# Output projection of a two-direction Mamba block: from pieces between the scans, copied out by ScalarE, to one block ahead of the scans, copied out by VectorE

**Profiler page.** The page is one execution under the profiler, slowest core; times in us unless marked ns, Lnnn a source line. Parts: engine busy times, 40 slices in busy tenths (PEclk is TensorE's granted clock), DMA queues, the critical chain, the costliest instruction groups (busy, mean ns, idle before and its releaser), DMA issues. The chain is left out here.

```text
span 6620.6 us, 36000 instructions; the slowest of 8 cores (6595.0 to 6620.6 us)
## 1 busy us (share of the span) xinstructions
PE 2764.2 (42%) x7908; PEld 933.5 (14%) x8066; DVE 4697.4 (71%) x5351; ACT 2117.7 (32%) x3486; POOL 449.4 (7%) x782
## 2 busy tenths in 40 slices
PE   2053333433343333333344444444444444334588
PEld 1010011100110011111111111111111111111233
DVE  3327888588858885788848884888678885887012
ACT  3013334233333333333323333333333343333000
POOL 0100000000000000000000000000000000000111
PEclk9965555655565556655576666666766666556799
DMA  5521111111111111111131111111111111000533
GB/s 192 150 46 46 22 22 24 47 23 22 24 44 26 23 23 44 24 22 26 24 73 35 34 32 47 35 32 35 50 31 32 36 30 47 20 23 23 136 98 108
DMA packets 149844, 303.29 MB, mean 46 GB/s; under 512 B 53360, under 2 KB 70400, under 8 KB 146560
## 3 DMA queue, kind: packets, MB, share of 16 engines
q0 software_dynamic: 85936, 241.80, 15.7%
q1 hardware_dynamic: 63696, 59.18, 2.9%
HBM read 331.35 MB, written 50.59 MB: 58 GB/s over the span
## 5 line engine op out<-in xcount | busy, mean ns | idle before, releaser
L732 ACT ACTIVATE dA_sl<-delta_sb,A_sb 128x512 bf16<-128x512 bf16 x2048 | 1308.7, 710 | 2378.1 <-DVE h_sl L784 1953.3
L799 PE MATMUL py<-h_sl,ident 128*128 128x512 bf16 x2015 | 903.1, 596 | 2743.6 <-DVE h_sl L784 2154.5
L758 DVE TENSOR_TENSOR_SCAN h_sl<-dA_sl,hcar,dBu_sb 128x512 bf16<-128x512 bf16 x1024 | 1231.3, 1264 | 27.7 <-DVE dBu_sb L747 1.4
L765 DVE TENSOR_TENSOR_SCAN h_sl<-dA_sl,hcar,dBu_sb 128x512 bf16<-128x512 bf16 x1024 | 1231.3, 1263 | 27.4 <-DVE dBu_sb L747 0.9
L747 DVE TENSOR_TENSOR dBu_sb<-du_sb,B_bc 128x2048 bf16<-128x2048 bf16 x512 | 625.0, 1221 | 359.3 <-ACT dA_sl L732 293.8
L799 PEld LDWEIGHTS py<-h_sl,ident 128*128 128x128 bf16 x2048 | 231.8, 127 | 3355.4 <-issue 3340.8
L535 PE MATMUL pdb<-xn_cm,wslot 128*128 128x512 bf16 x1006 | 440.1, 612 | 580.9 <-DMA wslot<-win_sl_b 285.2
L784 DVE TENSOR_TENSOR h_sl<-h_sl,C_bc 128x2048 bf16<-128x2048 bf16 x512 | 627.3, 1225 | 55.9 <-DVE hcar L775 4.5
L446 PE MATMUL pw<-xn_cm,w1f 128*128 128x512 bf16 x995 | 387.2, 553 | 5.3 <-issue 4.6
L535 PE MATMUL px<-xn_cm,wslot 128*128 128x512 bf16 x999 | 327.5, 483 | 62.6 <-DMA wslot<-win_sl_f 46.9
L864 PE MATMUL pw<-Y_sb,wout_sb 128*128 128x512 bf16 x1001 | 268.0, 424 | 71.1 <-ACT cstage L874 32.2
(11 more groups left out here) (117 smaller groups left out, 2670.8 us busy)
## 6 DMA issues: line engine op xcount, KB each, us to landing
wslot<-win_sl_f POOLq DMA_DIRECT2D x128, 256.0 KB, 3.9
wslot<-win_sl_b POOLq DMA_DIRECT2D x128, 256.0 KB, 4.1
xst<-x SPq DMA_DIRECT2D x32, 512.0 KB, 3.7
wstg<-w1t_sl POOLq DMA_DIRECT2D x8, 2048.0 KB, 9.9
wstg<-w2t_sl POOLq DMA_DIRECT2D x32, 512.0 KB, 3.8
B_bc<-bc_scr POOLq DMA_DIRECT2D x8, 2048.0 KB, 8.6
C_bc<-bc_scr POOLq DMA_DIRECT2D x8, 2048.0 KB, 13.1
qst<-w1t_sl POOLq DMA_DIRECT2D x64, 256.0 KB, 3.8
```

The costliest lines, as they stand in the source:

```text
L732: e.activation(out=o, in_=i, func=AF.Exp, scale=sc),
L758: e.tensor_tensor_scan(out=o, data0=d0, data1=d1, initial=i, op0=ALU.mult, op1=ALU.add),
L765: e.tensor_tensor_scan(out=o[:, ::-1], data0=d0[:, ::-1], data1=d1[:, ::-1], initial=i, op0=ALU.mult, op1=ALU.add),
L799: e.matmul(out=o, lhsT=ident[:], rhs=r, start=st, stop=sp), sPE if last else None)
```

**Old kernel.**

| what | value |
|---|---|
| time, median of 3 runs | 6625.14 us (6620.27 to 6629.93) |
| profiled execution, its own time | 6622.23 us |
| its span, slowest core (core 2) | 6620.6 us |
| spans of the eight cores | 6595.0 to 6620.6 us |
| mean granted TensorE clock of the cores | 0.674 to 0.679 |
| VectorE busy | 4697.4 us, 71% of the span |
| TensorE matmuls busy | 2764.2 us, 42% |
| ScalarE busy | 2117.7 us, 32% |
| GpSimd busy | 449.4 us, 7% |
| scans (L758 and L765), VectorE, 2048 of them | 1231.3 us each line, 1264 and 1263 ns of one |
| copy of a projection tile (L874), ScalarE, 64 of them | 38.2 us, 597 ns of one |
| 128x512 PSUM read on VectorE (L691) | 745 ns of one |
| stores of the copied tiles to `cat_scr`, issue to landing | 2.0 us median, 13.0 us longest |

**Reference program.**

```python
# x: (8, 2048, 1024); D_INNER 2048, D_STATE 16, D_CONV 4, DT_RANK 64, d_ff 4096
def mamba(x):                                   # once forward, once on the flipped sequence
    u, z  = split(x @ win.T)                    # 2 x 2048 channels
    u     = silu(causal_conv4(u) + bconv)
    dt, Bm, Cm = split(u @ wx.T)                # 64, 16, 16
    delta = softplus(dt @ wdt.T + bdt)
    h_t   = exp(delta_t * A) * h_(t-1) + (delta_t * u_t) * B_t    # 16 states a channel
    y_t   = sum_n h_t[n] * C_t[n] + u_t * Dp
    return (y * silu(z)) @ wout.T               # the output projection
xn = layernorm(x)
s  = concat([mamba_f(xn), mamba_b(xn)]) @ wproj.T + bproj
g  = silu(relu(xn @ Wq1.T + b1) @ Wq2.T + b2)   # Wq: weights quantized to -1, 0, 1
return x + s * g
```

**Modification.** The function that emits one projection tile becomes one that emits all eight, and it is called once, ahead of the scans of the next job. The copy out of `pw` goes from ScalarE's queue (`activation` with Copy) to VectorE's (`tensor_copy`), with VectorE's semaphore. The shared record `pw_ev` of the last copy out of `pw` is replaced by waits for the last ReLU and for the last projection copy. The hidden layer's pump is called behind group 1 of channel tile 0 in every job from 4 on, and the extra call in channel tile 1 is gone. The load of the backward projection weights is emitted ahead of channel tile 0 of job 4 instead of behind it.

```diff
@@ h1_evac
-                        mk["pw_ev"] = h1s["relu"][q]
@@ pump_h1
-                    pv = mk.get("pw_ev")
-                    if pv:
-                        b.wait("tensor", sA, pv)
+                    pr = h1s["relu"].get(q - 1)
+                    if pr:
+                        b.wait("tensor", sA, pr)
+                    wv = mk["wout_ev"].get(NKD - 1)
+                    if wv:
+                        b.wait("tensor", sV, wv)
@@ emit_B_et, behind the y matmuls of group g
-                    if et == 0 and mk.get("cpend") is not None and g < 3:
-                        emit_C_dt(mk["cpend"], 2 * g + 2)
-                        emit_C_dt(mk["cpend"], 2 * g + 3)
-                        if g == 2:
-                            mk["cpend"] = None
                     if g == 0 and et + 1 < NET:
                         emit_prep_v(j, et + 1)
-                    if g == 0 and et == 1 and j >= 4:
-                        pump_h1(1)
                     if g == 1:
...
-                        if j >= 4 and not (et == 0
-                                           and mk.get("cpend") is not None):
+                        if j >= 4:
                             pump_h1(1)
@@ emit_C_dt becomes emit_C
+            def emit_C(j):
...
+                b.wait("tensor", sV, mk["gate"][(j, NET - 1)])
+                hv = h1s["relu"].get(h1s["qe"] - 1)
+                if hv:
+                    b.wait("tensor", sA, hv)
+                if j > 0:
+                    b.wait("tensor", sBulkG, mk["wout_ld"])
                 for dt in range(NKD):
+                    if dt > 0:
+                        b.wait("tensor", sV, mk["wout_ev"][dt - 1])
+                    elif j > 0:
+                        b.wait("tensor", sV, mk["wout_ev"][NKD - 1])
+                    for et in range(NET):
...
+                    b.wait("vector", sPE, v)
+                    mk["wout_last"][j] = v
+                    if dt >= 2:
+                        b.wait("vector", sCat[dt % 2], mk["cat_dma"][dt - 2])
+                    elif j > 0:
+                        b.wait("vector", sCat[dt % 2], mk["cat_dma"][NKD - 2 + dt])
+                    mk["wout_ev"][dt] = b.op("vector", lambda e,
+                        o=cstage[:, (dt % 2) * TC:(dt % 2 + 1) * TC], pb=pw:
+                        e.tensor_copy(out=o, in_=pb[:]), sV)
+                    b.wait("gpsimd", sV, mk["wout_ev"][dt])
+                    mk["cat_dma"][dt] = b.dma("gpsimd", sCat[dt % 2],
+                        cat_scr[row0 + dt * P:row0 + (dt + 1) * P, t0:t0 + TC],
+                        cstage[:, (dt % 2) * TC:(dt % 2 + 1) * TC])
@@ the loop over jobs
                 if j >= 1:
-                    emit_C_dt(j - 1, 0)
-                    emit_C_dt(j - 1, 1)
-                    mk["cpend"] = j - 1
+                    emit_C(j - 1)
                 if j == 4:
...
+                    mk["wout_ld"] = emit_wout_load("b", mk["wout_last"][3])
                 for et in range(NET):
                     emit_B_et(j, et)
-                    if j == 4 and et == 0:
-                        mk["wout_ld"] = emit_wout_load("b", mk["wout_last"][3])
```

More of the change, by code:

```diff
@@ L843, in emit_B_et @@
                 mk["bc_users"][j] = mk["scan"][GG["n"] - 1]
-            def emit_C_dt(j, dt):
+            def emit_C(j):
                 s, c, half = jobs[j]
@@ L850, in emit_C_dt @@
                 row0 = 0 if fwd else D
[L851 to L881, removed]
-                for dt in range(NKD):
-                    emit_C_dt(j, dt)
+                b.wait("tensor", sV, mk["gate"][(j, NET - 1)])
+                hv = h1s["relu"].get(h1s["qe"] - 1)
@@ new lines, in emit_C @@
+                if hv:
+                    b.wait("tensor", sA, hv)
+                if j > 0:
+                    b.wait("tensor", sBulkG, mk["wout_ld"])
+                for dt in range(NKD):
+                    if dt > 0:
[3 more added lines that the diff above has]
+                    for et in range(NET):
+                        last = (et == NET - 1)
+                        v = b.op("tensor", lambda e, o=pw[:],
+                                 w=wout_sb[:, et * D + dt * P:et * D + (dt + 1) * P],
+                                 r=Y_sb[:, et * TC:(et + 1) * TC],
+                                 st=(et == 0), sp=last:
+                                 e.matmul(out=o, lhsT=w, rhs=r, start=st, stop=sp),
+                                 sPE if last else None)
+                    b.wait("vector", sPE, v)
[11 more added lines that the diff above has]
+                        cstage[:, (dt % 2) * TC:(dt % 2 + 1) * TC])
```

**Estimate beforehand.** VectorE sets the pace but starves at job changes. Per change, 59.7 us of waits less 38 and 1.6 is near 20, taken as 18 to 19; seven times makes 130 us, so 6495 us, between 6462 and 6540.

**Effect.** Change in run time: -2.1%.

| | before | after |
|---|---|---|
| median of 8 runs each | 6624.89 us (6619.11 to 6630.27) | 6484.09 us (6478.47 to 6492.14) |
| ratio | 1 | 0.9789, 95% interval 0.9778 to 0.9799 |
| profiled execution: its own time, slowest core's span | 6622.23, 6620.6 us (core 2) | 6487.34, 6485.8 us (core 3) |
| VectorE busy | 4697.4 us (71%) | 4739.6 us (73%) |
| ScalarE busy | 2117.7 us (32%) | 2086.4 us (32%) |

The account below looks back on a forecast made before the run.

Parts of the forecast that it names:

- 38 us for the block: At each job change, the eight projection tiles ahead of the scans start the first multiplication near 1209 instead of 1171.4.
- 1.6 us for a ReLU: Subtracted from each job change's gain; in the backward jobs the projection also waits about 3.7 us for a ReLU.
- ScalarE's copies starve VectorE of exponentials: First channel tile of a new job: copies queued between exponentials; all waits there, sign step and B included, 59.7 us a change.
- A tile every 4.6 us, eight in 37 us: Projection block with VectorE copying: estimated 4.6 us a tile, 37 us for eight, from today's last projection at 4.51 us.
- A late store costs 4 us at every job change: In the projection block, the third copy waits for the first store, late beside B and C broadcasts; 4 us allowed.
- The ReLU's 3.7 us as the whole price of a late block: In the backward jobs the projection block also waits about 3.7 us for a ReLU.
- the moved hidden-layer matmuls: The two sets of hidden-layer matmuls that move by a group were to stay under VectorE's work.
- The rival, TensorE at half clock through the block and 6660 us: Projection tiles take 7.8 us or more, VectorE waits over 62 us a change, near 6660 us; slower was given 0.05.

**Why the prediction was right.**

The prediction was 6495 us, from 6462 to 6540, and the measured time is 6484.09 us: a gain of 140.8 us where 130 were forecast. The main cause of the outcome is the order. While the projection of the old job stood in pairs between the scan groups, a pair's 16 + 16 matmuls, its copies, the next exponentials and the next group on VectorE followed each other in a ring, 23.6 us a group where the scans alone need about 8. With the eight tiles in one block ahead of the scans and ScalarE still copying (and the load of the output weights and the hidden layer's pump moved as in the whole change), the ratio to before was 0.9786 (0.9768 to 0.9804), against 0.9789 for the whole change. 121 us of that gain lay at the seven job changes, the stretches from the last small matmuls of a job to the end of the next job's first channel tile, which took 690.7 us before. VectorE's copies are not needed for it.

That the number came so near is in part luck. The sum had 20.1 us a job change (59.7 us of waits, less 38 us for the block and 1.6 us for a ReLU), cut to 18 to 19 for what was not seen; seven times 20.1 is 140.7 us, the measured gain, but its terms were off both ways, as follows.

**ScalarE's copies starve VectorE of exponentials: true, but not the root.** The waits that this step counted (417.9 us, or 59.7 us a job change) were there and went, though 19.6 us of them did not belong to the job changes. The step laid them on ScalarE's queue, where the copies stood between the exponentials, and named only behind that TensorE, which stands behind the y sums of the scan group before. With the copies alone moved to VectorE and the pieces left in place, the ratio was 0.9910 (0.9884 to 0.9936), 60 us: the exponentials ran ahead, and VectorE then waited for TensorE's pairs instead, 20.1 us a group. Both halves of the change cut the same ring, so their gains don't add: in the seven job changes the order alone saved 121 us, the copies alone 72, both 124.6.

**A tile every 4.6 us, eight in 37 us: true.** Measured were 4.63 us from copy to copy where nothing else was waited for, 3.61 of them matmuls, and the copy took 0.691 us, where the estimate went by another PSUM read of this size on VectorE, 0.745 us.

**A late store costs 4 us at every job change: wrong in its spread.** The third copy needs the staging buffer of the first, and so the end of its store. That wait came in three of seven changes only. With four staging buffers instead of two the seven changes took 554.1 us instead of 566.1 in the median of the cores. On the two cores that ran no tile at a clock of 0.81 in either profile they took 18 and 24 us less, so the store cost 12 to 24 us in all, not 28. In jobs 5 to 7 a ReLU holds the block back, so that the stores come later than the broadcasts; and in job 3 the block waits for the new direction's constants.

**The ReLU's 3.7 us as the whole price of a late block: too low.** In the backward jobs the block stands behind a ReLU of the hidden layer, 4.7 to 5.0 us. TensorE stood idle meanwhile and ran the first tile of jobs 5 to 7 in 6.1 to 6.5 us instead of 3.6. The trace before already had such first tiles, 5.2 to 5.8 us at these jobs on its slowest core. This and the store's shorter sum pull against each other: 17.8 us a job change were measured, 18 to 19 forecast.

**The load of the backward output weights: the term that was left out.** Its move is in the diff, and no number was given to it. It had stood in front of the next input weights, and VectorE lost 16.4 us behind it in channel tile 1 of job 4. Those 16.4 us stood in the 417.9 us all the same, as if the projection's copies had caused them. The channel tiles 1 to 15 of that job took 608.0 us before and 592.8 after; with the load put back alone 600.0, with the load and the extra hidden-layer call put back 605.2. These 15.2 us and the 124.6 us of the job changes make 139.8 of the 140.8 us. The prediction held that the moved hidden-layer matmuls would stay under VectorE's work. That is true of the place that they went to, but the place that they left had a price: there the ReLU stood ahead of ScalarE's exponentials while TensorE waited for weights, and 5 of the 15 us come back with it. What the last 2.8 us hang on stays open.

**The rival, TensorE at half clock through the block and 6660 us, did not come.** On the slowest core, the granted clock was 1.00, which is 2.4 GHz, in the two runs of tiles of job 1, ahead of the wait for the store and behind it. Among the projection's tiles of that core it was lower only in those that followed idle time of TensorE, as 0.69 in the tile behind the store's wait and 0.55 to 0.58 in the first tiles of jobs 5 to 7. On cores 6 and 7 most of the block of job 2 ran at 0.81, 4.36 us a tile, beginning ahead of the wait for the store.

The Trainium skill's page "Perfetto Trace Analysis", section "Tensor Engine Instruction (MATMUL, LD_WEIGHTS)", says that ScalarE and VectorE work strictly in the order of their queues. The trace agrees: before the change four exponentials that needed nothing from the hidden layer started at 3436.47, right behind a ReLU that had waited 10.00 us for its matmuls.

**What to carry to other kernels.**

Before work is spread between the steps of a loop to hide it, count the ring that it closes: work that waits for a step and is waited for by the next one adds its whole length, on whichever engine its last piece runs, and in one block it can cost less although nothing hides it. A wait on an engine's name in a profile tells who came last, not which of two changes will remove it; make each half alone. When a diff moves a bulk load, give it a term: ask what it will stand ahead of in its queue.

**What the runs showed of the hardware.**

TensorE's granted clock had a value between its two levels. In the kernel with four staging buffers, where the block ran with gaps of about 1 us between tiles, these are the two halves of the block of job 1 on core 7 (columns: stretch, its length, busy time of each engine, granted clock, share of DMA time, GB/s):

```profile
1172.00:1190.00 18.00, 14.37 (x64) 5.88 (x63) 3.44 (x5) 8.77 (x13) 3.45 (x7) 1.00 0.67 257
1190.20:1210.50 20.30, 17.26 (x64) 6.53 (x64) 2.08 (x3) 0.00 (x0) 2.16 (x4) 0.81 0.08 27
```

The four tiles of the first half are 3.61 to 3.63 us of matmuls each, those of the second 4.36, and a step grows from 4.56 to 5.37 us. In the same execution cores 2 to 5 ran this whole block at the faster pace, so the 0.81 isn't there in every core. Nor does it belong to the four buffers: in the profile of the change itself cores 6 and 7 had it in the block of job 2, and with the block copied by ScalarE all of cores 4 to 7 had it in the block of job 4. In the profiles of this case, wherever a core ran tiles of a block of eight at this pace (4.3 to 4.4 us), its neighbour (0 and 1, 2 and 3, 4 and 5, 6 and 7) did so in the same block. The Trainium skill's page "TensorE: Matmul & The Clock Gate", section "Seeing it yourself", tells of a limiter of peak current that takes the whole die to 13/16 (81.2%) of the clock; the 0.81 agrees with that figure. Whether the rest of the die slowed at the same moment can't be read here, because each core's times count from its own start, and no run here shows what set it off.
